# Order of TensorE's and ScalarE's work in a latent attention step, and bias rows in bfloat16

## What was changed

In the latent attention, TensorE's step begins with the turn of queries (or of the keys of odd groups) and the product of probabilities and values; then come the ternary products, with the down product among them, then the rest. In a step that has an output product, the query and key products and the value products now stand ahead of it, and it closes `tensor`; in other steps the query and key products stand ahead of the turn of the ternary hidden rows. ScalarE does the perceiver's copies and exponentials, then the ternary part, then squares and the copy of the turned probabilities; the copies of the latents move ahead of the squares. VectorE adds the output to the residual at the end of its perceiver part, and the ternary `swish` moves to the late part. The bias of both output products is split into three bfloat16 rows, and one float32 one-row product becomes three bfloat16 ones.

```diff
+def three_rows(dve, row, rest, rows, done, base):
+    dve.wait_ge(done, base)
+    dve.tensor_copy(rows[:, 0, :], row).then_inc(done, 1)
+    dve.wait_ge(done, base + 1)
+    dve.tensor_tensor(rest, row, rows[:, 0, :], ALU.subtract).then_inc(done, 1)
+    dve.wait_ge(done, base + 2)
+    dve.tensor_copy(rows[:, 1, :], rest).then_inc(done, 1)
+    dve.wait_ge(done, base + 3)
+    dve.tensor_tensor(rows[:, 2, :], rest, rows[:, 1, :], ALU.subtract).then_inc(done, 1)
...
 # causal_attention, tensor
                 pe.matmul(ps_out[:, P:2 * P], oT[:, b, :], woT, start=True, stop=False)
-                pe.matmul(ps_out[:, P:2 * P], c.ones_row[:], b_out[:], start=False, stop=True).then_inc(out_made, 1)
+                for n in range(3):
+                    mm = pe.matmul(ps_out[:, P:2 * P], c.ones_b[0:1, :], b_rows[:, n, :], start=False, stop=n == 2)
+                mm.then_inc(out_made, 1)
...
 # perceiver, scalar: order of the parts of a step
-    copy queries / keys; exp, copy values; copy keys; squares; copy probsT; copy zT, z_h
+    scalar:      copy queries / keys; exp, copy values; copy keys; copy zT
+    scalar_rest: squares; copy probsT; z_h
...
 # perceiver, vector: order of the parts of a step
-    z; add experts, bn_stats; normalise; add output (x_done); bn_aggr; reduce_sum
+    z; add experts, bn_stats; normalise; bn_aggr; reduce_sum; add output (x_done)
...
 # perceiver, tensor: the first two parts (queries or odd keys, probabilities times values) are now tensor_turn
+        if out_tile(s) is None:
+            values(pe, s)
+            queries_and_keys(pe, s)
+        else:
+            queries_and_keys(pe, s)
+            values(pe, s)
+            t = out_tile(s)
+            pe.wait_ge(o_copied, 4 * (t + 1))
+            if t + 3 > NT:
+                pe.wait_ge(x_done, t)
+            else:
+                pe.wait_ge(kT_copied, 4 * (t + 3))
+            for u in range(H1 // 2):
+                pe.matmul(ps_t[:, 0:P], oT[:, t % 2, u].rearrange("p q n -> p (q n)"), w_out[:, u, :],
+                          start=(u == 0), stop=False)
+            for n in range(3):
+                mm = pe.matmul(ps_t[:, 0:P], c.ones_b[0:1, :], b_rows[:, n, :], start=False, stop=n == 2)
+            mm.then_inc(y_made, 1)
...
 # ternary
-    EARLY, LATE = (TURN, UP, GATE), (DOWN, TURN_H)
+    EARLY, LATE = (TURN, UP, GATE, DOWN), (TURN_H,)
...
 # ternary: the GATE part (swish) goes from the end of vector to the end of vector_late
...
 # build
             for s in range(tern.steps):
+                perc.scalar(act, s)
                 tern.scalar(act, s)
-                perc.scalar(act, s)
+                perc.scalar_rest(act, s)
                 tern.scalar_late(act, s)
...
             for s in range(tern.steps):
+                perc.tensor_turn(pe, s)
                 tern.tensor(pe, s, tern.EARLY)
                 perc.tensor(pe, s)
                 tern.tensor(pe, s, tern.LATE)
                 perc.tensor_rest(pe, s)
```

More of the change, by code:

```diff
@@ L89, in setup @@
     half_pow = m.sb("half_pow", [P, 16])
-    ones_row = m.sb("ones_row", [1, P])
     gate_cols = m.sb("gate_cols", [P, 4])
@@ L145, in gpsimd @@
         pool.wait_ge(picked, MASKED)
-        pool.memset(ones_row[:], 1.0).then_inc(filled, 1)
     def routing_constants(pool):
@@ L160, in routing_constants @@
                            base=0, pattern=[[1, E], [-1, E]], channel_multiplier=0).then_inc(picked, 1)
-    ALL_FILLED, BASIC, MASKED, ALL_PICKED = 9 + 2 * E, 6, 8, 10
+    ALL_FILLED, BASIC, MASKED, ALL_PICKED = 8 + 2 * E, 5, 8, 10
     def load(act):
@@ L182, in setup @@
     stage.ident, stage.ident_b, stage.causal, stage.head_mask, stage.half_pow = ident, ident_b, causal, head_mask, half_pow
-    stage.ones_row, stage.tanhs, stage.before, stage.ones_b, stage.first_key = ones_row, tanhs, before, ones_b, first_key
+    stage.tanhs, stage.before, stage.ones_b, stage.first_key = tanhs, before, ones_b, first_key
     stage.multiples, stage.in_front, stage.tanhs_done = multiples, in_front, tanhs_done
@@ L203, in causal_attention @@
     bo = m.sb("bo", [1, D])
-    b_out = m.sb("b_all", [1, D])
+    b_out, b_rest, b_rows = m.sb("b_all", [1, D]), m.sb("b_rest", [1, D]), m.sb("b_rows", [1, 3, D], BF16)
     stats = m.sb("stats", [P, 2, 6])
@@ L329, in vector @@
                 dve.tensor_tensor(b_out[:], ps_out[0:1, 0:D], bo[:], ALU.add).then_inc(b_out_done, 1)
+                three_rows(dve, b_out[:], b_rest[:], b_rows, b_out_done, 1)
             if live(s, 0):
@@ L514, in tensor @@
             if s == 3:
-                pe.wait_ge(b_out_done, 1)
+                pe.wait_ge(b_out_done, 5)
                 c.count_tensor(pe)
@@ L947, in perceiver @@
     qk_gain = m.sb("qk_gain", [P, 1])
-    b_out = m.sb("b_out", [1, D])
+    b_out, b_rest, b_rows = m.sb("b_out", [1, D]), m.sb("b_rest", [1, D]), m.sb("b_rows", [1, 3, D], BF16)
     expert_y = m.sb("expert_y", [P, FETCH, TOP, D])
@@ L987, in perceiver @@
         "probs_normed", "probs_turned", "probsT_copied", "o_made", "o_copied", "y_made", "x_done"))
-    LOADED, READY = 16 * 4, 2
+    LOADED, READY = 16 * 4, 6
     def context_of(q):
@@ L1026, in prepare @@
         dve.tensor_scalar(mask_row[:], mask_in[:], -FAR, FAR, ALU.mult, ALU.add).then_inc(ready, 1)
+        three_rows(dve, b_out[:], b_rest[:], b_rows, ready, 2)
     def norm_context(dve, t):
@@ L1101, in scalar, with scalar_rest @@
             copy_keys(act, s - 5)
+        if live(s, 2, G) and (s - 2) % 4 == 0:
+            t, b = (s - 2) // 4, ((s - 2) // 4) % 2
+            act.wait_ge(z_turned, t + 1)
+            if t >= 2:
+                act.wait_ge(z_l_done, t - 1)
+            for src, places in enumerate((slice(0, 4, 3), slice(1, 3))):
+                act.activation(zT[:, b, places, :], ps_t[:, src * P:(src + 1) * P].rearrange("p (q n) -> p q n", q=2),
+                               ACT.Identity, bias=columns[:, 2 + src:3 + src],
+                               scale=columns[:, src:src + 1]).then_inc(zT_done, 1)
+    def scalar_rest(act, s):
         if live(s, 3, G):
@@ L1116, in scalar @@
             t, b = (s - 2) // 4, ((s - 2) // 4) % 2
[L1117 to L1123, removed]
             act.wait_ge(zT_done, 2 * (t + 1))
@@ L1184, in vector @@
                                          ALU.min, ALU.mult).then_inc(kq_normed, 1)
[L1185 to L1189, removed]
         if live(s, 0, G) and s % 4 == 0:
@@ L1203, in vector @@
                                AX.X).then_inc(reduced, 1)
+        t = out_tile(s)
+        if t is not None:
+            dve.wait_ge(y_made, t + 1)
+            dve.scalar_tensor_tensor(xres[:, t, :], ps_t[:, 0:P], c.tanhs[:, 1:2], xres[:, t, :],
+                                     ALU.mult, ALU.add).then_inc(x_done, 1)
     def three(pe, out, s_h, s_l, cols):
@@ L1220, in turn_keys, with values, queries_and_keys, tensor_turn @@
         mm.then_inc(k_turned, 1)
-    def tensor(pe, s):
+    def values(pe, s):
+        if live(s, 7, G):
+            g = s - 7
+            t, quarter = g // 4, g % 4
+            first = W_KV + INNER + quarter * QUARTER
+            if g >= 2:
+                pe.wait_ge(o_copied, g - 1)
+            elif g >= 1:
+                pe.wait_ge(v_copied, g)
+            for q in range(2):
+                mm = three(pe, ps_vp[:, q * QUARTER:(q + 1) * QUARTER], keys_of(z_h, t, q), keys_of(z_l, t, q),
+                           slice(first, first + QUARTER))
+            mm.then_inc(v_made, 1)
+    def queries_and_keys(pe, s):
+        if live(s, 3, G):
+            g = s - 3
+            t, half, quarter = g // 4, (g // 2) % 2, g % 4
+            if g % 4 == 0:
+                pe.wait_ge(z_l_done, t + 1)
+            for keys, n in products(g):
+                out = ps_kq[n % 3]
+                if n >= 3:
+                    pe.wait_ge(kq_normed, n - 2)
+                if keys:
+                    first = W_KV + quarter * QUARTER
+                    for q in range(2):
+                        mm = three(pe, out[:, q * QUARTER:(q + 1) * QUARTER], keys_of(z_h, t, q), keys_of(z_l, t, q),
+                                   slice(first, first + QUARTER))
+                else:
+                    first = W_Q + half * HALF
+                    mm = three(pe, out[:], latents_of(z_h, t), latents_of(z_l, t), slice(first, first + HALF))
+                mm.then_inc(kq_made, 1)
+    def tensor_turn(pe, s):
         if s == 0:
@@ L1253, in tensor @@
             mm.then_inc(o_made, 1)
+    def tensor(pe, s):
         if live(s, 2, G) and (s - 2) % 4 == 0:
@@ L1262, in tensor @@
             pe.transpose(ps_t[:, P:2 * P], z[:, b, :], c.ident[:]).then_inc(z_turned, 1)
-        t = out_tile(s)
-        if t is not None:
+        if live(s, 5, G) and (s - 5) % 2 == 0:
+            turn_keys(pe, s - 5)
+        if out_tile(s) is None:
[4 more added lines that the diff above has]
+            values(pe, s)
+            t = out_tile(s)
             pe.wait_ge(o_copied, 4 * (t + 1))
```

(20 more changed lines are left out.)

## The program it belongs to

```python
x = x + tanh(g_xattn[0]) * attention(layernorm(x), ctx)          # 16 heads, causal, output bias bo
x = x + tanh(g_ffn[0])   * experts(layernorm(x))                 # 8 experts, top 2
x = x + tanh(g_xattn[1]) * latent_attention(ctx, layernorm(x))   # 16 heads of 64
x = x + tanh(g_ffn[1])   * ternary_ffn(layernorm(x))

def latent_attention(x, latents):
    xn, ln = layernorm(x, ln_x_g, ln_x_b), layernorm(latents, ln_l_g, ln_l_b)
    q = heads(ln @ Wq)
    k, v = split(concatenate([xn @ Wkv, ln @ Wkv], axis=1))
    sim = (rmsnorm(q, qn_g) * scale) @ rmsnorm(k, kn_g).T
    out = softmax(where(mask, sim, max_neg)) @ v
    return merge(out) @ Wout + bout

def bitlinear(x, w):                                  # rows to 8 bits, weights to -1, 0, 1
    return act_quant(x) @ weight_quant(w).T
def ternary_ffn(x):
    return bitlinear(silu(bitlinear(x, w_gate)) * bitlinear(x, w_up), w_down)
```

## Where the time went without the edit

| what | value |
|---|---|
| median of 3 runs | 405.89 us (404.95 to 406.55) |
| profiled execution | 404.31 us, span 402.6 us on the slowest core |
| busy TensorE, VectorE, ScalarE, GpSimd | 310.7, 277.2, 250.5, 195.3 us |
| chain that ended last | TensorE 60%, ScalarE 12%, VectorE 11%, issue 10% |

### Profiler output for the unedited kernel

The page is one execution under the profiler, slowest core; times in us unless marked ns, Lnnn a source line. Parts: engine busy times, 40 slices in busy tenths (PEclk is TensorE's granted clock), DMA queues, the critical chain, the costliest instruction groups (busy, mean ns, idle before and its releaser), DMA issues.

```text
span 402.6 us, 9378 instructions; the slowest of 8 cores (395.6 to 402.6 us)
## 1 busy us (share of the span) xinstructions
PE 310.7 (77%) x3251; PEld 227.5 (57%) x3279; DVE 277.2 (69%) x690; ACT 250.5 (62%) x660; POOL 195.3 (49%) x232
## 2 busy tenths in 40 slices
PE   1889897314999996177789899899888998876752
PEld 1456567212777774045566677676667666655621
DVE  3378775884797775154768777788788786855554
ACT  1488775432666662137678978969688796775232
POOL 5678864306333300566745657656575464511130
PEclk9999996555999998559799999999999999999865
DMA  7433133561122331000000000000000000000000
GB/s 172 154 100 101 51 99 98 148 182 40 41 55 54 55 34 33 26 2 14 8 9 2 14 2 15 3 15 2 2 22 2 2 7 2 8 2 2 7 7 22
DMA packets 12228, 16.22 MB, mean 40 GB/s; under 512 B 1955, under 2 KB 9254, under 8 KB 12182
## 3 DMA queue, kind: packets, MB, share of 16 engines
q1 hardware_dynamic: 9718, 12.53, 11.2%
q0 software_dynamic: 1248, 2.56, 3.6%
q10 hardware_dynamic: 1216, 0.53, 0.5%
HBM read 13.05 MB, written 2.56 MB: 39 GB/s over the span
## 4 chain that ended last, share of the span: by engine, by line
PE 60%; ACT 12%; DVE 11%; issue 10%; POOL 2%; DMA 2%; another core or an unknown queue 0%; ACTq 0%; DVEq 0%; POOLq 0%
PE bank L1271 4%; PE bank L1208 4%; PE bank L844 4%; PE bank L843 4%; PE bank L1209 4%; PE bank L1314 4%; PE bank L845 4%; PE bank L1207 4%; PE bank L1219 3%; PE bank L1335 3%; PE bank L1239 3%; PE bank L871 2%; ACT perceiver_kT L1070 2%; ACT perceiver_qT L1083 2%; ACT perceiver_zT L1121 2%
## 5 line engine op out<-in xcount | busy, mean ns | idle before, releaser
L1062 POOL TENSOR_TENSOR perceiver_rnorm<-perceiver_square_sums,half_pow 128x8 f32<-128x8 f32 x48 | 79.1, 1657 | 35.3 <-DVE perceiver_square_sums L1202 35.1
L1093 ACT ACTIVATE probs<-bank,perceiver_neg_peak 128x128 f32<-128x128 f32 x128 | 45.3, 372 | 2.6 <-DVE perceiver_neg_peak L1133 2.5
L1202 DVE TENSOR_REDUCE perceiver_square_sums<-perceiver_squares 128x8 f32<-128x512 f32 x48 | 31.8, 682 | 21.5 <-ACT perceiver_squares L1108 21.5
L1208 PE MATMUL bank<-w_l,perceiver_z_h 128*128 128x256 bf16 (+1 forms) x144 | 42.9, 298 | 3.3 <-POOL perceiver_z_l L1056 2.6
L1209 PE MATMUL bank<-w_h,perceiver_z_l 128*128 128x256 bf16 (+1 forms) x144 | 42.7, 296 | 0.0
L823 POOL DMA_INDIRECT experts_rows_blk<-z_out,row_of x23 | 22.2, 965 | 37.4 <-PE bank L853 25.9
L1207 PE MATMUL bank<-w_h,perceiver_z_h 128*128 128x256 bf16 (+1 forms) x133 | 38.4, 289 | 2.1 <-DVE oT L1141 2.1
L1181 DVE SCALAR_TENSOR_TENSOR perceiver_qk_n<-perceiver_rnorm,bank 128x512 f32<-128x512 f32 x48 | 31.7, 681 | 5.8 <-POOL perceiver_rnorm L1062 5.5
L1108 ACT ACTIVATE perceiver_squares<-bank 128x512 f32<-128x512 f32 x48 | 27.9, 608 | 9.6 <-PE bank L1209 8.7
L1044 POOL DMA_INDIRECT perceiver_expert_y<-sorted_y,slot x16 | 16.3, 1018 | 23.9 <-DMA sorted_y<-experts_rows_blk 20.2
L1141 DVE COPY oT<-bank 128x256 f32<-128x256 f32 x32 | 13.6, 424 | 19.8 <-PE bank L1250 19.7
(11 more groups left out here) (249 smaller groups left out, 885.1 us busy)
## 6 DMA issues: line engine op xcount, KB each, us to landing
attention_raw<-split_w SPq DMA_DIRECT2D x16, 480.0 KB, 3.6
sorted_y<-experts_rows_blk SPq DMA_DIRECT2D x23, 64.0 KB, 1.5
ternary_raw<-tern_w SPq DMA_DIRECT2D x1, 768.0 KB, 6.7
z_out<-z_rows SPq DMA_DIRECT2D x8, 64.0 KB, 2.9
perceiver_w_out<-perc_out SPq DMA_DIRECT2D x1, 512.0 KB
out<-xres SPq DMA_DIRECT2D x8, 64.0 KB, 1.5
experts_rows_blk<-z_out,row_of POOLq DMA_INDIRECT x23, 2.9
ctx_rows<-ctx ACTq DMA_DIRECT2D x1, 320.0 KB, 5.5
```

Source lines behind the costliest of these rows:

```text
L1062: pool.tensor_tensor(rnorm[:, b], square_sums[:, b], c.half_pow[:, 0:8], ALU.pow).then_inc(rnorm_done, 1)
L1093: act.activation(probs[:, b, u], scores[:, u // 2, u % 2, :], ACT.Exp, bias=neg_peak[:, b, u:u + 1], accum_out=sums[:, b, u:u + 1]).then_i ...
L1202: dve.reduce_sum(square_sums[:, b], squares[:, b].rearrange("p (h d) -> p h d", d=D1), AX.X).then_inc(reduced, 1)
L1208: pe.matmul(out, s_h, w_l[:, cols], start=False, stop=False)
```

## Forecast, written ahead of the run

TensorE was taken to bound the last stage, busy 35.60 of 40 us. Waits of 10.6 us plus 1.6 us of bias products gave 12.2 us; less a quarter, 9 us, hence 397 us, range 391 to 402.5 us.

## Timing with the edit

The edit saved 3.4% of the run time.

| what | before | after |
|---|---|---|
| median | 406.03 us (404.95 to 406.55, 4 runs) | 392.17 us (390.36 to 393.66, 4 runs) |
| span of the slowest core | 402.6 us | 391.4 us |
| busy TensorE, VectorE, ScalarE | 310.7, 277.2, 250.5 us | 312.3, 280.6, 247.4 us |

The changed kernel is faster by 13.9 us; the ratio of the runs is 0.966 with a 95% interval of 0.961 to 0.971. TensorE's busy time hardly moved, so the time came out of its idle time.

The account below looks back on a forecast made before the run.

Parts of the forecast that it names:

- TensorE's idle time is what there is to gain: Last stage, from about 210 us: time comes out where TensorE stands still, 4.4 us idle in 40, some 15 us to 350 us.
- a sum of 12.2 us: All on TensorE's path: 10.6 us of waits taken away, plus 0.2 us for each of eight bias products, 1.6 us.
- The discount: A quarter taken off the 12.2 us, since part of each wait will come back at the next semaphore, leaving 9 us.
- The four waits that the sum named: TensorE's waits after 200 us: output product, turn of hidden rows, query turn and turn of quantised rows; together 10.6 us.
- key copy: Output product waits 4.4 us in all for it; behind the split products the copy is long done.
- hidden rows: Their turn on TensorE waits 2.2 us for the bank VectorE reads; query and key products now fill that wait.
- latent copies: The query turn waits 2.3 us for these ScalarE copies, which now come ahead of the squares.
- quantised rows: Their turn waits 3.5 us for GpSimd; behind the query turn and value product it loses about half, 1.7 us.
- The bias product: Three one-row bfloat16 products in place of two float32 passes save about 0.2 us, eight times, 1.6 us.
- the splitting operations: Four small VectorE operations added to each preparation, counted as nothing, like the bias saving in the first stage.
- The way to a slower kernel: Output product and bias shortly before the query turn awaiting VectorE's late addition: six tiles lose 2.3 us each, 410 us; slower 0.08.
- The end of the kernel as it was: The kernel's end, where the ternary chain runs from operation to operation, should stay as it is.

## Review

### Why the prediction was right, and where it missed

The main cause: TensorE sets the pace of the latent attention and ternary pipeline, and the new order leaves it almost no wait. Over the same work, from the query turn that starts at 210.3 us in both kernels to the last query turn, its idle time fell from 13.4 us (140.87 less 127.49 busy) to 2.8 us (128.69 less 125.91), and its busy time by another 1.6 us. The stretch is 12.2 us shorter; the end behind it is 1.0 us longer, which makes the 11.2 us between the two profiled executions (13.9 us between the medians). Two halves make it up, nearly independent as far as the noise of some 2 us tells: the latent part ahead of the ternary part on TensorE and ScalarE together took the kernel from 406.2 to 399.9 us; queries, keys and values ahead of the output product (with queries and keys ahead of the turn of the hidden rows) took it to 398.8 us; both together, with float32 biases, took it from 405.8 to 392.3 us.

- **That TensorE's idle time is what there is to gain** was right. It was busy 35.6 of 40 us before and 39.7 after.
- **The forecast of 397 us, from a sum of 12.2 us less a quarter for waits that come back,** had the mechanism and the direction right and the size too small. The discount failed: next to nothing came back. That the undiscounted 12.2 us meet the 12.2 us of the stretch is in part luck. The four waits that the sum named took 7.4 us there before (key copy 3.4, hidden rows 1.6, latent copies 1.7, quantised rows 0.7) and none after, and five bias products some 0.8 us, 8.2 us in all; the other 4.0 us came from waits and gaps that the sum left out. The rest of its terms, 4.0 us, lay outside the stretch, most of it in the end behind the last query turn, which got no shorter. With 0.3 us of idle in 40, the next semaphore was nowhere late, although VectorE is now busy 35.7 and ScalarE 35.1 us of 40.
- **The output product behind the query, key and value products, 4.4 us for the key copy.** It has no wait now, but the wait that was listed was only a part of what the place costs. With the output product alone put back ahead in the changed kernel, the time was 399.3 us, 7 us more (some 6.3 us without a lower clock on five cores), and the output product waited for no key copy. The values then come 2 us later, ScalarE stands at the value copy (1.78 us), the squares behind it are late, VectorE's sums too (1.91 us), and the addition that frees the bank holds up the query turn by 1.3 us. A wait list names the last link; this chain through three engines was not in it.
- **ScalarE's latent copies ahead of the squares, 2.3 us as a term of its own.** As a term to be added this failed. ScalarE's new order alone made the kernel slower (409.3 against 405.8 us): the tanh stood behind a value copy that waited 1.98 us, VectorE stood 3.31 us for the tanh, and the query turn waited 2.3 us for VectorE's addition. After such waits TensorE's granted clock fell to 0.50 for some 3.3 us at a time; by an estimate from its mean of 0.96 over 80 us that is 3.2 of the 3.5 us, so the order itself gained nothing and cost little. TensorE's and VectorE's order alone gained nothing either (410.6 us): ScalarE waited 1.15 us for a ternary turn that TensorE now did last, and TensorE waited 0.9 us for the query copy behind it; between the first and the last query turn the time was as before (174.8 against 174.5 us), and what made the kernel slower as a whole was not tested. The gain of these two parts exists only with the same order on both engines. The prediction priced each wait as if its cure were free.
- **The turn of quantised rows, half of 3.5 us.** In the list of waits the size was right: 3.5 us became 1.7 us. But only 0.7 us of it lay ahead of the last query turn; the rest lay in the end of the kernel, which got no shorter. In its place the waits of the key turn for the query copies (2.0 us in twelve waits before, 0.7 us after) were there to gain, which the sum left out.
- **The bias product, 0.2 us eight times, and the splitting operations as nothing.** From start to start the product fell from 0.42 us (311.48 to 311.90) to 0.26 us (283.16 to 283.42), 1.3 us for eight. But with float32 biases the changed kernel took 392.3 us, no more than the 392.2 us with bfloat16. The four operations in the first stage were not free there: the first took 1.85 us, TensorE waited 0.72 us for the last of them and 1.47 us for the rows that were normalised after them, and the first output product of that stage came 1.0 to 2.1 us later than in the kernels with float32 biases. Whether that reaches the latent attention is not shown: its start at 175.9 us (mean of the cores) lies within the 174.2 to 177.1 us of the six kernels with float32 biases.
- **The way to a slower kernel, 2.3 us lost to each of six tiles because the output product stands last,** did not come: no wait of the query turn for the addition is left. With the products' order alone, three such waits of 0.3 us at most were seen. The work between (turn of the probabilities and scores, 284.96 - 283.42 = 1.5 us) is just enough to hide the addition, which ended at 284.81 us, 0.15 us ahead of the query turn. The 2.3 us did show, with ScalarE's order alone and the output product early.
- **The end of the kernel as it was.** Nearly: it became 1.0 us longer, with a granted clock of 0.73 there instead of 0.81.

The Trainium skill (PSUM — Partial Sum Buffer, Engine vs sequencer instructions) says of the queues of ScalarE, VectorE and GpSimd that they are "strict FIFO", and that matrix products start in program order. By that rule an operation that waits holds all behind it, however ready. The traces agree: with TensorE's and VectorE's order alone ScalarE stood 1.15 us before a copy of 0.27 us, and for the last 0.8 us the query turn was done and its copy waited behind.

### What to carry to other kernels

When one software pipeline runs on several engines that each take their work in a fixed order, change the order of producer and consumer together: here each alone gained nothing (4.8 us slower with TensorE's and VectorE's, 3.5 us with ScalarE's), and both together with the order of the products gained 13.5 us. When such a run comes out slower, read the granted clock before pricing the waits: most of those 3.5 us were a lower clock behind waits of 2.3 us. Put long work that others need late (here a 2 us output product) behind short work that feeds other engines, and follow a wait back over all engines before giving it a price. When the bounding engine has independent work in the same step, expect its listed waits to vanish whole, and look whether small preparations elsewhere are really free.

### What was not expected of the hardware

A copy of a single row of 128 numbers on VectorE took 1.85 us in the changed kernel, on each of the cores looked at, where the next copy of the same size took 0.21 us. GpSimd's timeline of core 0 has, at the same time:

```profile
11.93 1.90 POOL L438 TENSOR_TENSOR attention_k_wide<-attention_kT,head_mask 128x1024 f32<-128x1024 f32 x1 [1.67 <-ACT attention_qT L513]
```

That operation ends at 13.83 us and the copy, begun at 12.06 us, at 13.91 us. On core 6 the pair is 14.05 to 15.95 us and 14.18 to 16.03 us. So the copy ended with GpSimd's operation both times. A second operation of VectorE did the same, the normalisation for which TensorE waited 1.47 us. On core 4:

```profile
15.98 1.91 DVE L410 TENSOR_SCALAR attention_z<-xres,attention_mean_var,attention_rstd 128x128 f32<-128x128 f32 x1 [0.66 <-POOL attention_rstd L452]
```

```profile
15.92 1.90 POOL L438 TENSOR_TENSOR attention_k_wide<-attention_kT,head_mask 128x1024 f32<-128x1024 f32 x1
```

In the kernel before, the same normalisation ran from 14.36 us on core 4, ahead of GpSimd's next such operation at 15.76 us, and took 0.35 us. Not every operation is held up: VectorE's statistics at 11.94 us in that kernel took 0.27 us beside a GpSimd operation from 11.92 to 13.82 us. The Trainium skill (GPSIMD Engine Reference, Specifications) gives GpSimd's interfaces to the on-chip memory as shared with VectorE, with contention in some kinds of instruction. The traces agree: the normalisation took 1.91 us beside GpSimd's operation and 0.35 us away from it. For the copy of the single row no run here moved one of the two away from the other.
